# Block 1's context features divided 128 + 64 with the 64 laid out twice, five split products in place of six

## The chip, the cores and the metric

One Trainium2 chip, all 8 cores, each with 4 of the 32 sequences and a copy of every weight. No core speaks with another. The time is the device time of the slowest core in microseconds; lower is better.

## The reference, cut to what matters

Two transformer blocks over x (32, 100, 256), conditioned by a vector (32, 256) and a context (32, 361, 192). Each block has self-attention, cross-attention to the context and an MLP. Block 1's cross-attention, with 16 heads of 64:

```
ctx_n = _ln(context, ca_lnc_w, ca_lnc_b)          # over 192 features, eps 1e-5
k, v = split(ctx_n @ wkv, 2)                      # wkv: 192 x 2048
sim = rope(heads(q)) @ rope(heads(k)).T * 64 ** -0.5
o = softmax(sim) @ heads(v)                       # 100 queries x 361 keys
```

## The kernel before, in words

Features lie on partitions, tokens on columns. The two blocks of a core's four sequences are one stream of attention groups (`Schedule.ORDER`): for each group n TensorE makes its scores, transposes the probabilities of group n-3, takes the dense steps that a timetable written out by hand gives to n, and makes the value products of group n-5 (two groups at once, at every second n). A cross group is one head, a self group four. Every engine goes through its own list in that order and waits on semaphores; nothing is reordered. VectorE makes the maximum of each group, ScalarE its exponentials, both take turns at copying transposed probabilities, and both take the dense steps' results out of PSUM (three banks for dense steps, in turn).

The steps that the change touches, by their names in the timetable, `/block/sequence/part`:

- `ws/1/0/i`, eight of them, in block 0's time: the weights of block 1's keys and values, loaded in four stages (`load_stage`; two weights by two chunks of 96 rows) into one buffer, are divided into a high part, rounded to fp32r (ScalarE, line 798), and a low part, the rest (GpSimd, line 753), both in `ck_split` or `cv_split`. A stage is loaded when GpSimd has read the one before.
- `cst`, `cnm` (VectorE, lines 1009 to 1014 and 1100): the layer norm of a sequence's context, which is loaded with its 361 tokens on partitions in three tiles of 121 (`load_context1`, two DMAs on SP's queue).
- `ct/1/s/c`: TensorE transposes chunk c of 96 features (line 1286), ScalarE applies the norm's weight and bias twice, once plain and once rounded (line 923), VectorE makes the low part (line 1106), all to `ctx_split`.
- `ck/1/s/i`, eight per sequence: the keys of two heads, 128 features of them by 362 tokens. `cv/1/s/i`, six per sequence: the values of eight heads for one tile of 121 tokens, 512 columns. Each is a sum over two chunks of 96 features, and in each chunk over three products of split parts (`SPLIT`: high by high, high by low, low by high), so six products in one PSUM bank, through `accumulate` (line 1188, which records every accumulated product of the kernel, so forms are told by their names):

```python
return accumulate(ps[:, 0:MR], [(ck_split[:, w_, c, i * P:(i + 1) * P], ctx_split[:, x_, c])
                                for c in range(CC) for w_, x_ in SPLIT])
```

Keys then go through rotation (`rotate`: VectorE lines 1056 and 1058, GpSimd lines 726 and 727) and are split again for the scores (`ks`, lines 826 and 1139). Around these steps TensorE has three more kinds of work: cross scores (line 1345, 128 contracted rows by 362 columns, two products), transposes of probabilities (line 1379) and value products (line 1426, results of 64 or 32 features, so 64 or 32 columns of the array). In self groups the scores are products that contract 64 rows (line 1365; in block 1 even groups take rows 0 to 63, odd ones rows 64 to 127). A full fp32 product is recorded as two instructions, an fp32r product as one.

Of the kernel before, what the change touches and what calls it, by code (L numbers as in the profile page):

```python
# [18 lines left out]
ALU = mybir.AluOpType  # L19
# [15 lines left out]
CC = DC // KC  # L35
MP = 121
# [341 lines left out]
def two_blocks(nc, a, out):  # L378
    plan = Schedule()
    NG = len(plan.groups)  # L380
    with ExitStack() as ctx:
# [70 lines left out]
        stage = view(v_start, KC, WIDTH[1])  # L452
# [4 lines left out]
        ctx_in, ctx_whole = view(ctx_start, MP, NM, DC), view(ctx_start + NM * DC, KC, M)  # L457
# [9 lines left out]
        negmax = carve(N, PROBS, SELF_HEADS)  # L467
        sums, rinv = carve(N, SUM_SLOTS, H), carve(N, SUM_SLOTS, H)
        rinv_wide, inverse = carve(N, CW[1] // PARTS[1] * P), carve(P, INVERSE_SLOTS, CW[1] // PARTS[1] * N)
        assert used[0] <= ARENA, used[0]  # L470
        ctx_split = sb("ctx_split", [KC, 2, CC, MR], F32R)
        q_split = sb("q_split", [P, QUERY_SLOTS, 2, QUERY_HEADS, N], F32R)
        ck_split, cv_split = sb("ck_split", [KC, 2, CC, WIDTH[1]], F32R), sb("cv_split", [KC, 2, CC, WIDTH[1]], F32R)
# [35 lines left out]
        def split_weight(i):  # L509

            chunk, part = divmod(i, STAGE_PARTS)
            which, c = divmod(chunk, CC)
            width = WIDTH[1] // STAGE_PARTS
            return (ck_split, cv_split)[which][:, :, c], slice(part * width, (part + 1) * width)
# [24 lines left out]
        def weight(L, name):  # L539
# [5 lines left out]
            *plan.loads, "ctx1", "stage",  # L545
# [58 lines left out]
        with nc.Block() as block:  # L604
            @block.sync
            def _(sp):
# [9 lines left out]
                def load_context1(s):  # L616

                    sp.wait_ge(dense_ready, LIN["ct", 1, s - 1, CC - 1] if s else LIN["cv", 0, SEQS - 1, 1])
                    whole, rest = MCH[-1]
                    load(ctx_in[:, 0:NM - 1, :], a["ctx"][s, 0:whole].rearrange("(t p) d -> p t d", p=MP), "ctx1")  # L620
                    load(ctx_in[0:rest, NM - 1, :], a["ctx"][s, whole:M], "ctx1")

                def load_stage(i):
                    if i:

                        sp.wait_ge(pool_done, POOLS["ws", 1, 0, STAGE_PARTS * i - 1])
                    else:

                        sp.wait_ge(part_ready, plan.part_at[0, "self", 2, 0] + 1)
                    which, c = divmod(i, CC)  # L630
                    load(stage, a["w1_" + ("ck", "cv")[which]][:, c], "stage")
# [26 lines left out]
                load_bias1(0)  # L658
                load_stage(0)
# [30 lines left out]
            def _(pool):  # L690
# [38 lines left out]
                def dense_step(step):  # L729
# [19 lines left out]
                    elif kind == "ws":  # L749
                        dst, cols_ = split_weight(i)  # L750

                        pool.wait_ge(act_done, ACTS[step])
                        nc.gpsimd.tensor_tensor(dst[:, 1, cols_], stage[:, cols_], dst[:, 0, cols_], ALU.subtract).then_inc(pool_done, 1)
# [21 lines left out]
            def _(act):  # L775
# [13 lines left out]
                def dense_step(step):  # L789
# [4 lines left out]
                    if kind == "ws":  # L794
                        _, L, s, i = step
                        dst, cols_ = split_weight(i)
                        act.wait_ge(loaded["stage"], 16 * (i // STAGE_PARTS + 1))
                        return nc.scalar.copy(dst[:, 0, cols_], stage[:, cols_])
# [113 lines left out]
                    if kind == "ct":  # L912
                        if i == 0 and s:

                            act.wait_ge(dense_ready, max(LIN["cv", 1, s - 1, 2 * NM - 1], LIN["ck", 1, s - 1, CW[1] - 1]))
                        if s or i:

                            act.wait_ge(dve_done, DVES["ct", 1, s, i - 1] if i else DVES["ct", 1, s - 1, CC - 1])
                        else:

                            act.wait_ge(dense_ready, LIN["cv", 0, SEQS - 1, 1])
                        for dst in (ctx_whole, ctx_split[:, 0, i, 0:M]):
                            ins = nc.scalar.activation(dst, ps[0:KC, 0:M], ACT.Identity, bias=at["lnc_b"][0:KC, i:i + 1],
                                                       scale=at["lnc_w"][0:KC, i:i + 1])
                        return ins
# [42 lines left out]
            def _(dve):  # L968
# [93 lines left out]
                def dense_step(step):  # L1062
# [29 lines left out]
                    if kind == "cst":  # L1092
                        dve.wait_ge(loaded["ctx1"], 32 * (s + 1))
                        if s == 0:
                            dve.wait_ge(ctx_cleared, 1)
                        return variance([ctx_in[:, t] for t in range(NM)], c_stats, c_mv, c_veps, EPS[1])
# [71 lines left out]
                for h in range(2):  # L1168

                    nc.vector.tensor_scalar(ctx_split[:, h, :, M:MR], spread(at["mask"][0:KC, 0:CC], [KC, CC, 1]), 0.0, None,  # L1170
                                            ALU.mult).then_inc(cleared, 1)
# [13 lines left out]
            def _(pe):  # L1185
# [22 lines left out]
                def dense_step(step):  # L1208
# [74 lines left out]
                    if kind == "ct":  # L1283
                        pe.wait_ge(dve_done, DVES["cnm", 1, s, 0])
                        for t, (m0, mn) in enumerate(MCH):
                            mm = nc.tensor.transpose(ps[0:KC, m0:m0 + mn], ctx_in[0:mn, t, i * KC:(i + 1) * KC], ident[0:mn, 0:mn])
# [8 lines left out]
                    if kind == "ck":  # L1295
                        return accumulate(ps[:, 0:MR], [(ck_split[:, w_, c, i * P:(i + 1) * P], ctx_split[:, x_, c])
                                                        for c in range(CC) for w_, x_ in SPLIT])
                    if kind == "cv":
                        p, t = divmod(i, NM)
                        m0, mn = MCH[t]  # L1300
                        return accumulate(ps[0:mn, 0:BANK], [(ctx_split[:, x_, c, m0:m0 + mn], cv_split[:, w_, c, p * BANK:(p + 1) * BANK])
                                                             for c in range(CC) for w_, x_ in SPLIT])
# [217 lines left out]
```

## Time and profile before

| | |
|---|---|
| time, median of 3 runs | 546.05 us (545.0 to 546.94) |
| the profiled execution: its time, its span on the slowest core | 544.67 us, 542.8 us |
| spans of the 8 cores | 540.5 to 542.8 us |
| mean granted TensorE clock of the cores | 0.949 to 0.959 |
| busy: TensorE, ScalarE, VectorE, GpSimd | 486.5, 342.4, 334.4, 208.3 us |
| context key products (L1188, `ctx_split,ck_split`) | 192, 41.8 us busy |
| context value products (L1188, `cv_split,ctx_split`) | 144, 38.5 us busy |
| self scores (L1365) | 256 instructions, 30.4 us busy |
| DMA | 22.03 MB, mean 41 GB/s |

Products are pipelined: each record reaches from a product's start to its modelled end, and the next has started long before. Busy times and mean durations of TensorE are therefore no prices; the chain of waits and the distances between starts are. The granted clock has two levels, 1.0 and 0.5 of 2.4 GHz; a stretch's figure is the mean of these.

### The profile page before, as it was taken

The page shows a single profiled execution, that of the slowest core. Times are in us where ns is not written, and L with a number is a line of the kernel's source. Part 1 is how long each engine was busy: PE and PEld are TensorE (multiplying, and loading weights), DVE is VectorE, ACT ScalarE, POOL GpSimd, SP SyncE. Part 2 cuts the span into 40 slices and gives each one's busy share as a digit, 9 for nine tenths or more (in the row PEclk, how much of TensorE's full clock was granted, in tenths as well). Part 3 has the DMA queues.
Part 4 walks back from the last instruction along what each step waited for, and adds up shares of the span by engine and source line. Part 5 has one row for each costly group of instructions (what it writes and reads, how often), then busy time and mean ns, then how long its engine had stood idle before and what let it go on. Part 6 is the DMA issues. An engine that isn't in the chain of part 4 may idle for free.

```text
span 542.8 us, 10491 instructions; the slowest of 8 cores (540.5 to 542.8 us)
## 1 busy us (share of the span) xinstructions
PE 486.5 (90%) x3480; PEld 402.3 (74%) x3480; DVE 334.4 (62%) x810; ACT 342.4 (63%) x1043; POOL 208.3 (38%) x250
## 2 busy tenths in 40 slices
PE   2799989999997988989698989999889887999986
PEld 2787768777886855778587777787778777877865
DVE  2323546365634662376788767378798796988640
ACT  1358675466784445666678774668774769677833
POOL 3001132334441554335545249353437334335200
PEclk9969989699999898999989999999989999999998
DMA  7940000832100002000000050000000000000000
GB/s 208 284 174 2 9 31 22 289 118 68 31 1 2 0 1 99 1 3 22 0 2 2 7 177 2 2 0 2 22 2 0 2 1 0 2 2 16 0 2 16
DMA packets 8020, 22.03 MB, mean 41 GB/s; under 512 B 972, under 2 KB 4284, under 8 KB 6560
## 3 DMA queue, kind: packets, MB, share of 16 engines
q1 hardware_dynamic: 7968, 21.36, 12.6%
q8 instruction: 30, 0.49, 0.4%
q14 instruction: 22, 0.18, 0.1%
HBM read 20.95 MB, written 0.41 MB: 39 GB/s over the span
## 4 chain that ended last, share of the span: by engine, by line
PE 61%; DVE 17%; ACT 10%; issue 6%; POOL 2%; DMA 2%; SPq 1%; ACTq 0%; DVEq 0%; POOLq 0%
PE dense L1188 35%; PE features_out L1426 7%; PE score L1345 7%; PE turned L1379 6%; PE score L1365 4%; DVE arena L983 3%; DVE kc L1139 3%; ACT arena L945 2%; DMA arena<-in_w_qkv 2%; DVE q_split L1129 2%; DVE arena L1056 1%; ACT q_split L816 1%; ACT kc L826 1%; DVE arena L1122 1%; DVE arena L991 1%
## 5 line engine op out<-in xcount | busy, mean ns | idle before, releaser
L1188 PE MATMUL dense<-arena 128*128 128x200 f32 (+9 forms) x944 | 211.9, 374 | 20.0 <-ACT arena L793 8.9
L1188 PEld LDWEIGHTS dense<-arena 128*128 128x128 f32 (+5 forms) x944 | 160.7, 198 | 45.8 <-issue 15.9
L945 ACT ACTIVATE arena<-score,arena 100x361 f32<-100x361 f32 (+1 forms) x256 | 114.7, 458 | 84.6 <-DVE arena L983 81.6
L983 DVE TENSOR_REDUCE arena<-score 100x1 f32<-100x361 f32 (+1 forms) x160 | 85.2, 534 | 78.9 <-PE score L1345 45.4
L726 POOL TENSOR_TENSOR arena<-arena 128x361 f32<-128x361 f32 (+1 forms) x56 | 60.0, 1072 | 107.8 <-DVE arena L1058 105.9
L1345 PE MATMUL score<-kc,q_split 128*100 128x362 f32 x256 | 77.1, 384 | 6.8 <-ACT arena L945 4.6
L1379 PE MATMUL turned<-arena 100*121 100x100 f32 (+2 forms) x512 | 80.0, 270 | 0.0
L1379 PEld LDWEIGHTS turned<-arena 100*121 100x121 f32 (+2 forms) x512 | 72.8, 177 | 3.7
L1426 PE MATMUL features_out<-arena 121*64 121x100 f32 (+5 forms) x1024 | 60.0, 261 | 4.2 <-issue 2.7
L1426 PEld LDWEIGHTS features_out<-arena 121*64 121x64 f32 (+5 forms) x1024 | 43.0, 125 | 25.0 <-issue 20.7
L727 POOL TENSOR_TENSOR arena<-arena 128x361 f32<-128x361 f32 (+1 forms) x56 | 59.5, 1063 | 4.4
L955 ACT COPY arena<-turned 121x300 f32<-121x300 f32 (+1 forms) x87 | 37.2, 427 | 36.4 <-PE turned L1379 36.0
L714 POOL TENSOR_TENSOR arena<-arena 100x1 f32<-100x1 f32 (+1 forms) x28 | 17.0, 607 | 96.9 <-DVE arena L1014 91.6
L945 ACT ACTIVATION_READ_ACCUMULATOR arena<-score,arena 100x1 f32 x256 | 52.5, 205 | 0.0
L1345 PEld LDWEIGHTS score<-kc,q_split 128*100 128x100 f32 x256 | 36.2, 173 | 21.0 <-ACT arena L945 7.9
L1139 DVE TENSOR_TENSOR kc<-arena,kc 64x361 fp32r<-64x361 f32 x64 | 43.9, 687 | 6.2 <-ACT kc L826 4.7
L1056 DVE TENSOR_TENSOR arena<-arena 128x361 f32<-128x361 f32 (+1 forms) x56 | 36.2, 647 | 16.8 <-ACT arena L786 16.3
L1188 PE MATMUL dense<-ctx_split,ck_split 96*128 96x362 f32 x192 | 41.8, 355 | 3.4 <-DVE ctx_split L1106 2.7
L742 POOL COPY arena<-arena 100x512 f32<-100x512 f32 (+1 forms) x24 | 13.8, 576 | 71.8 <-DVE arena L1004 35.0
L1188 PE MATMUL dense<-cv_split,ctx_split 96*121 96x512 f32 (+1 forms) x144 | 38.5, 405 | 1.9 <-ACT arena L786 1.9
L1188 PEld LDWEIGHTS dense<-ctx_split,ck_split 96*128 96x128 f32 x192 | 33.3, 198 | 5.1 <-issue 3.0
L826 ACT CAST kc<-arena 64x361 fp32r<-64x361 f32 x64 | 31.4, 490 | 8.3 <-POOL arena L727 7.9
(69 smaller groups left out, 541.8 us busy)
## 6 DMA issues: line engine op xcount, KB each, us to landing
arena<-in_w_f SPq DMA_DIRECT2D x4, 1024.0 KB, 13.3
arena<-in_ctxT SPq DMA_DIRECT2D x4, 270.8 KB, 9.3
arena<-in_wada SPq DMA_DIRECT2D x1, 1024.0 KB, 15.2
arena<-in_wmod SPq DMA_DIRECT2D x1, 1024.0 KB, 17.2
arena<-in_w_q SPq DMA_DIRECT2D x1, 1024.0 KB, 4.8
arena<-in_w_k SPq DMA_DIRECT2D x1, 1024.0 KB, 7.9
arena<-in_w_v SPq DMA_DIRECT2D x1, 1024.0 KB, 10.5
arena<-in_w_o SPq DMA_DIRECT2D x1, 1024.0 KB, 13.1
```

Source lines behind the costliest of these rows:

```text
L726: then_wait(nc.gpsimd.tensor_tensor(runs, runs, repeat(cos[:, 0:n], shape), ALU.mult))
L727: nc.gpsimd.tensor_tensor(dst, dst, swapped[:, ri % ROPE_SLOTS, 0:reps * n], ALU.add).then_inc(pool_done, 1)
L826: ins = nc.scalar.copy(split_keys(s, c)[own, t, 0:M], kc1_raw[own, key_chunk(s, c) % RAW_SLOTS])
L945: ins = nc.scalar.activation(prob[:, n % PROBS, k * keys:(k + 1) * keys], score[0:N, n % SCORE_BANKS, k * keys:(k + 1) * keys], ACT.Exp, b ...
L955: nc.scalar.copy(probT[0:p, n % PROBS, 0:width], turned[0:p, n % TRANSPOSE_BANKS, 0:width])\
L983: nc.vector.tensor_reduce(negmax[:, n % PROBS, 0:heads], score[0:N, n % SCORE_BANKS, 0:heads * keys].rearrange("p (h k) -> p h k", h=heads ...
L1056: then_wait(nc.vector.tensor_tensor(sw.rearrange("p (r n) -> p r n", n=n), dst.rearrange("p (r n) -> p r n", n=n), repeat(sin[:, 0:n], [P, ...
L1139: ins = nc.vector.tensor_tensor(keys[others, t, 0:M], kc1_raw[own, key_chunk(s, i) % RAW_SLOTS], keys[own, t, 0:M], ALU.subtract)
L1188: mm = nc.tensor.matmul(out_, stationary, moving, start=(n == 0), stop=(n == len(pairs) - 1))
L1345: mm = nc.tensor.matmul(score[0:N, n % SCORE_BANKS, 0:MR], split_query(L, s, r)[:, part, head], key, start=part == 0, stop=part == 1)
L1379: mm = nc.tensor.transpose(turned[0:mn, n % TRANSPOSE_BANKS, t * N:(t + 1) * N], prob[:, n % PROBS, m0:m0 + mn], ident[0:N, 0:N])
L1426: mm = nc.tensor.matmul(acc, vals, probs, start=start, stop=stop)
```

## The change

The 192 context features are divided 128 + 64 instead of 96 + 96. The 64 are laid out twice, on partitions 0 to 63 and 64 to 127 of the second chunk: in the context (`ctx_in` has 256 columns per tile, the last 64 features loaded a second time, by two more DMAs per sequence) and in the weights' stage (two DMAs per stage, on 128 partitions). Of the second weight chunk the high part stands in rows 0 to 63 and the low part in rows 64 to 127 of the same slot. So one product of 128 rows makes high by high and high by low of the 64 features, and the fifth, of 64 rows, low by high. The norm's weight and bias get a tile of their own in this layout (`lnc`, four small DMAs of twelve bytes a partition ahead of the first stage). Every key chunk and value tile has five products. Timetable, queues and the other steps stay as they are.

```diff
@@ -449,12 +451,12 @@
         v_self = carve(N, 2, WIDTH[1])
-        stage = view(v_start, KC, WIDTH[1])
+        stage = view(v_start, P, WIDTH[1])
         swapped = carve(P, ROPE_SLOTS, PER_BANK * T)
         ctxT = carve(KC, 2, CC, M)
-        ctx_in, ctx_whole = view(ctx_start, MP, NM, DC), view(ctx_start + NM * DC, KC, M)
+        ctx_in, ctx_whole = view(ctx_start, MP, NM, WIDE), view(ctx_start + NM * WIDE, P, M)
         cos, sin = carve(P, M), carve(P, M)
...
@@ -465,12 +467,13 @@
         negmax = carve(N, PROBS, SELF_HEADS)
+        lnc = carve(P, CC, CC + 1)
         sums, rinv = carve(N, SUM_SLOTS, H), carve(N, SUM_SLOTS, H)
         assert used[0] <= ARENA, used[0]
-        ctx_split = sb("ctx_split", [KC, 2, CC, MR], F32R)
+        ctx_split = sb("ctx_split", [P, 2, CC, MR], F32R)
         q_split = sb("q_split", [P, QUERY_SLOTS, 2, QUERY_HEADS, N], F32R)
-        ck_split, cv_split = sb("ck_split", [KC, 2, CC, WIDTH[1]], F32R), sb("cv_split", [KC, 2, CC, WIDTH[1]], F32R)
+        ck_split, cv_split = sb("ck_split", [P, 3, WIDTH[1]], F32R), sb("cv_split", [P, 3, WIDTH[1]], F32R)
         at, pos = {}, 0
...
@@ -511,7 +514,22 @@
             width = WIDTH[1] // STAGE_PARTS
-            return (ck_split, cv_split)[which][:, :, c], slice(part * width, (part + 1) * width)
+            split, cols_ = (ck_split, cv_split)[which], slice(part * width, (part + 1) * width)
+            low = slice(REST, P) if c else slice(0, P)
+            return split[:, 2 * c, cols_], split[low, 1 + c, cols_], low, cols_
+
+        def split_products(first, second):
+
+            (a_high, a_low, a_rest, a_rest_low), (b_high, b_low, b_rest, b_rest_low) = first, second
+            return [(a_high, b_high), (a_high, b_low), (a_low, b_high), (a_rest, b_rest), (a_rest_low, b_rest_low)]
+
+        def split_context(cols_):
+
+            return [ctx_split[:, 0, 0, cols_], ctx_split[:, 1, 0, cols_], ctx_split[:, 0, 1, cols_], ctx_split[0:REST, 1, 1, cols_]]
+
+        def split_columns(split, cols_):
+
+            return [split[:, 0, cols_], split[:, 1, cols_], split[:, 2, cols_], split[0:REST, 2, cols_]]
...
@@ -617,8 +635,10 @@
                     whole, rest = MCH[-1]
-                    load(ctx_in[:, 0:NM - 1, :], a["ctx"][s, 0:whole].rearrange("(t p) d -> p t d", p=MP), "ctx1")
-                    load(ctx_in[0:rest, NM - 1, :], a["ctx"][s, whole:M], "ctx1")
+                    for at_, width in ((0, DC), (DC, REST)):
+                        tokens = a["ctx"][s, :, DC - width:DC]
+                        load(ctx_in[:, 0:NM - 1, at_:at_ + width], tokens[0:whole].rearrange("(t p) d -> p t d", p=MP), "ctx1")
+                        load(ctx_in[0:rest, NM - 1, at_:at_ + width], tokens[whole:M], "ctx1")
...
@@ -628,7 +648,18 @@
                     which, c = divmod(i, CC)
-                    load(stage, a["w1_" + ("ck", "cv")[which]][:, c], "stage")
+                    w = a["w1_" + ("ck", "cv")[which]]
+                    for rows_, src in ([(slice(REST, P), w[P - KC:KC, 1]), (slice(0, REST), w[P - KC:KC, 1])] if c else
+                                       [(slice(0, KC), w[:, 0]), (slice(KC, P), w[0:P - KC, 1])]):
+                        load(stage[rows_], src, "stage")
+
+                def load_affine():
+
+                    first = sum(n for name, n in COLS[:[name for name, _ in COLS].index("lnc_w")])
+                    affine = a["cols"][:, first:first + 2 * CC]
+                    for rows_, c, src in ((slice(0, KC), 0, affine[0:KC, 0:CC + 1]), (slice(KC, P), 0, affine[0:P - KC, 1:CC + 2]),
+                                          (slice(0, REST), 1, affine[P - KC:KC, 1:CC + 2]), (slice(REST, P), 1, affine[P - KC:KC, 1:CC + 2])):
+                        load(lnc[rows_, c], src, "lnc")
...
@@ -747,10 +779,10 @@
                     elif kind == "ws":
-                        dst, cols_ = split_weight(i)
+                        high, low, rows_, cols_ = split_weight(i)
                         pool.wait_ge(act_done, ACTS[step])
-                        nc.gpsimd.tensor_tensor(dst[:, 1, cols_], stage[:, cols_], dst[:, 0, cols_], ALU.subtract).then_inc(pool_done, 1)
+                        nc.gpsimd.tensor_tensor(low, stage[rows_, cols_], high[rows_], ALU.subtract).then_inc(pool_done, 1)
                     elif kind == "qs":
...
@@ -919,9 +951,10 @@
                             act.wait_ge(dense_ready, LIN["cv", 0, SEQS - 1, 1])
+                        if s == 0 and i == 0:
+                            act.wait_ge(loaded["lnc"], 16 * 4)
                         for dst in (ctx_whole, ctx_split[:, 0, i, 0:M]):
-                            ins = nc.scalar.activation(dst, ps[0:KC, 0:M], ACT.Identity, bias=at["lnc_b"][0:KC, i:i + 1],
-                                                       scale=at["lnc_w"][0:KC, i:i + 1])
+                            ins = nc.scalar.activation(dst, ps[:, 0:M], ACT.Identity, bias=lnc[:, i, CC:CC + 1], scale=lnc[:, i, 0:1])
                         return ins
...
@@ -1090,10 +1123,10 @@
                     if kind == "cst":
-                        dve.wait_ge(loaded["ctx1"], 32 * (s + 1))
+                        dve.wait_ge(loaded["ctx1"], 64 * (s + 1))
                         if s == 0:
                             dve.wait_ge(ctx_cleared, 1)
-                        return variance([ctx_in[:, t] for t in range(NM)], c_stats, c_mv, c_veps, EPS[1])
+                        return variance([ctx_in[:, t, 0:DC] for t in range(NM)], c_stats, c_mv, c_veps, EPS[1])
                     if kind == "cnm":
...
@@ -1283,7 +1316,7 @@
                         for t, (m0, mn) in enumerate(MCH):
-                            mm = nc.tensor.transpose(ps[0:KC, m0:m0 + mn], ctx_in[0:mn, t, i * KC:(i + 1) * KC], ident[0:mn, 0:mn])
+                            mm = nc.tensor.transpose(ps[:, m0:m0 + mn], ctx_in[0:mn, t, i * P:(i + 1) * P], ident[0:mn, 0:mn])
                         return mm
...
@@ -1293,13 +1326,13 @@
                     if kind == "ck":
-                        return accumulate(ps[:, 0:MR], [(ck_split[:, w_, c, i * P:(i + 1) * P], ctx_split[:, x_, c])
-                                                        for c in range(CC) for w_, x_ in SPLIT])
+                        return accumulate(ps[:, 0:MR], split_products(split_columns(ck_split, slice(i * P, (i + 1) * P)),
+                                                                      split_context(slice(0, MR))))
                     if kind == "cv":
                         m0, mn = MCH[t]
-                        return accumulate(ps[0:mn, 0:BANK], [(ctx_split[:, x_, c, m0:m0 + mn], cv_split[:, w_, c, p * BANK:(p + 1) * BANK])
-                                                             for c in range(CC) for w_, x_ in SPLIT])
+                        return accumulate(ps[0:mn, 0:BANK], split_products(split_context(slice(m0, m0 + mn)),
+                                                                           split_columns(cv_split, slice(p * BANK, (p + 1) * BANK))))
                     if kind in ("n1", "n2"):
```

The norm (`cnm`, line 1100) then goes over `ctx_in[:, t]` with 256 columns; its line is unchanged.

## Rows read from the trace of the kernel before

**Rows 1.** The page's engine table: busy us, share of the span, instructions.
```profile
PE 486.5 (90%) x3480; PEld 402.3 (74%) x3480; DVE 334.4 (62%) x810; ACT 342.4 (63%) x1043; POOL 208.3 (38%) x250
```

**Rows 2.** The page's chain that ended last: share of the span by engine.
```profile
PE 61%; DVE 17%; ACT 10%; issue 6%; POOL 2%; DMA 2%; SPq 1%; ACTq 0%; DVEq 0%; POOLq 0%
```

**Rows 3.** By stretch: length; busy PE, PEld, DVE, ACT, POOL; PEclk, DMA, GB/s.
```profile
356.00:404.00 48.00, 43.63 (x319) 35.87 (x317) 40.91 (x102) 34.28 (x100) 19.09 (x21) 0.98 0.03 7
404.00:424.00 20.00, 19.17 (x121) 16.58 (x119) 16.48 (x36) 10.84 (x29) 14.22 (x13) 0.87 0.00 1
424.00:475.00 51.00, 44.66 (x307) 38.18 (x305) 43.44 (x102) 39.31 (x97) 18.78 (x22) 0.97 0.00 1
475.00:505.00 30.00, 28.76 (x190) 23.75 (x191) 24.19 (x58) 21.95 (x59) 13.70 (x15) 1.00 0.03 8
```

**Rows 4.** Groups of instructions by form: key products (busy us, mean ns, idle before).
```profile
L1188 PE MATMUL dense<-ctx_split,ck_split 96*128 96x362 f32 x192 | 41.8, 355 | 3.4 <-DVE ctx_split L1106 2.7 <-ACT arena L911 0.4 <-ACT arena L841 0.2
```

**Rows 5.** The chain that ended last, 342 to 350 us: start, us, what.
```profile
342.37 1.72 PE dense L1188 x4
344.09 0.88 PE score L1365 x8
344.96 0.48 PE turned L1379 x4
345.44 1.03 PE dense L1188 x6
...
347.14 0.87 PE score L1365 x8
...
348.49 0.34 PE dense L1308 x4
348.84 1.41 PE dense L1188 x6
```

**Rows 6.** The chain, 141 to 142.5 us, in block 0's cross-attention.
```profile
141.38 0.50 PE score L1345 x2
...
142.18 0.33 PE score L1345 x2
```

**Rows 7.** TensorE's timeline: two context groups and what follows each.
```profile
253.91 1.25 PE L1188 MATMUL dense<-ctx_split,ck_split 96*128 96x362 f32 x6
255.01 0.50 PE L1345 MATMUL score<-kc,q_split 128*100 128x362 f32 x2
...
490.84 1.54 PE L1188 MATMUL dense<-cv_split,ctx_split 96*121 96x512 f32 x6
492.32 0.74 PE L1426 MATMUL features_out<-arena 121*64 121x100 f32 x12
```

**Rows 8.** The chain, 379 to 503 us: context norm and context groups on it.
```profile
379.39 0.41 DVE arena L1091
...
380.01 0.66 DVE arena L1100 x2
...
444.12 1.70 DVE arena L1100 x3
...
476.55 2.40 PE dense L1188 x12
...
502.55 1.01 PE dense L1188 x6
```

**Rows 9.** Busy time by stretch: 8 us at mostly the lower clock.
```profile
402.00:410.00 8.00, 7.62 (x37) 6.95 (x36) 6.37 (x14) 4.63 (x13) 4.19 (x4) 0.57 0.01 3
```

**Rows 10.** ScalarE's timeline around the third weight stage.
```profile
136.37 0.62 ACT L798 CAST cv_split<-arena 96x512 fp32r<-96x512 f32 x1 [0.36 <-DMA arena<-in_w_cv]
137.53 0.56 ACT L945 ACTIVATE arena<-score,arena 100x361 f32<-100x361 f32 x1 [0.54 <-DVE arena L983]
```

**Rows 11.** Timelines of SP and VectorE: the first context's loads and first reading.
```profile
204.88 42.20 SPq L608 DMA_DIRECT2D arena<-in_ctx  x4
...
216.00 0.83 DVE L1009 BATCH_NORM_STATS2 arena<-arena 121x6 f32<-121x192 f32 x3
```

More of the change, by code:

```diff
@@ L35 @@
 CC = DC // KC
+REST = DC - P
+WIDE = P + 2 * REST
 MP = 121
@@ L544, in two_blocks @@
         loaded = {name: sem(f"{name}_loaded") for name in (
-            *plan.loads, "ctx1", "stage",
+            *plan.loads, "ctx1", "stage", "lnc",
             "rows1_0", "rows1_1", "rows1_2", "w1_q", "w1_k", "w1_v", "w1_o", "w1_cq", "w1_co", "w1_f1", "w1_f2",
@@ L658, in _ @@
                 load_bias1(0)
+                load_affine()
                 load_stage(0)
@@ L795, in dense_step @@
                         _, L, s, i = step
-                        dst, cols_ = split_weight(i)
-                        act.wait_ge(loaded["stage"], 16 * (i // STAGE_PARTS + 1))
-                        return nc.scalar.copy(dst[:, 0, cols_], stage[:, cols_])
+                        high, _, _, cols_ = split_weight(i)
+                        act.wait_ge(loaded["stage"], 32 * (i // STAGE_PARTS + 1))
+                        return nc.scalar.copy(high, stage[:, cols_])
                     if kind in ("b1", "b2"):
@@ L1168, in _ @@
                 for h in range(2):
-                    nc.vector.tensor_scalar(ctx_split[:, h, :, M:MR], spread(at["mask"][0:KC, 0:CC], [KC, CC, 1]), 0.0, None,
+                    nc.vector.tensor_scalar(ctx_split[:, h, :, M:MR], spread(at["mask"][:, 0:CC], [P, CC, 1]), 0.0, None,
                                             ALU.mult).then_inc(cleared, 1)
```

## The prediction, made before the changed kernel was seen or run

> **What bounds the kernel now.** I read the page's engine table and its chain shares first. TensorE is busy 90% of the span [rows 1], and 61% of the chain that ends last is TensorE work against 17% VectorE and 10% ScalarE [rows 2]. Then the table by stretches, over the part where block 1's context work runs (250 to 505 us) [rows 3]: TensorE is full from 404 to 424 and from 475 to 505 (19.2 of 20, 28.8 of 30 us), but from 356 to 404 and from 424 to 475 VectorE is about as full (40.9 of 48, 43.4 of 51), and there the chain runs mostly over VectorE and ScalarE. So a microsecond of TensorE is worth a microsecond in some stretches and nothing in others. Last, the chain laid over TensorE's order of work, to see which context products lie on it and what follows each.
>
> The profiled execution took 544.67 us (span 542.8, 1.9 around it); the median of the three runs is 546.05, 1.4 above. I make the sum against the first and add it to the second.
>
> **What a pass costs.** A key chunk (`ck`) is six products of 362 columns, a value tile (`cv`) six of 512. By form one key product lasts 355 ns [rows 4], but products overlap, so that is no price. The chain has it: six key products take 1.03 us, 0.17 each; six value products 1.41 us, 0.235 each [rows 5]. Rows of the array are free: the score products contract 128 rows over the same 362 columns and take 0.33 us for two, 0.165 each [rows 6], so 128 in place of 96 costs nothing. There are 4 x 8 = 32 key chunks and 4 x 6 = 24 value tiles: one pass less is 32 x 0.17 + 24 x 0.235 = 11.1 us of TensorE. Of the stretches with these products, about 17 key chunks and 9 value tiles lie on the chain, whole or nearly (a pair of both at 476.55 with 2.40 us, the last at 502.55 [rows 8]); the others are off it. So the pure cut on the path is 17 x 0.17 + 9 x 0.235 = 5.0 us at most.
>
> **What the fifth pass costs besides.** The last of the five has 64 rows, in both operands. The trace has one kind of 64-row product, the self-attention scores (line 1365), and around it something shows. Eight of these instructions take 0.87 us although an instruction with 100 moving columns otherwise takes 0.34 / 4 = 0.085 [rows 5]: 0.87 - 0.68 = 0.19 us too much. Four transposes behind them take 0.48 where 0.34 is due: 0.14 too much. The same lies at the products with a narrow output (line 1426, 64 or 32 columns of the array): two scores behind them take 0.50 us, two scores behind a full-array transpose 0.33 [rows 6], 0.17 too much. So each change of the array's shape costs 0.14 to 0.19 us, in either direction. It isn't the upper half of the array that does it: in block 1 the groups take turns, one reads rows 0 to 63, as the new pass does, the next rows 64 to 127, and two that follow one another have 0.88 and 0.87 [rows 5].
>
> The Trainium skill, TensorEngine Tiling (Array Packing), section Tiling Modes, says that changing the mode, not just the tile, drains TensorE, and that a contraction of 64 rows is 2x row tiling; the trace agrees with 0.14 to 0.19 us per change. By a reading without that rule the new kernel would be 4.6 us faster (the first rival). The same skill, TensorE: Matmul & The Clock Gate, section LDWEIGHTS, has the load of weights go by their columns, which with 128 columns would put some 0.02 us on the 0.17 of 100.
>
> I take 0.19 for going into the 64-row pass (the row of exactly that change; its weights have 100 columns, the new ones 128 or 121, so it may be 0.20), and 0.17 for coming out (between 0.14 and 0.19). What follows the group decides the rest, read from TensorE's order of work, [rows 7] for one of each kind:
> - a full-array product follows (21 key chunks, 16 value tiles): in and out are both new. Key: -0.17 + 0.19 + 0.17 = +0.19. Value: -0.235 + 0.36 = +0.125.
> - the narrow products of line 1426 follow (9 and 7): a change was there already. Key +0.02, value -0.045.
> - the 64-row scores follow (2 and 1, as behind 348.84 in [rows 5]): the change only moves ahead. -0.17 and -0.235.
> Over all: 21 x 0.19 + 9 x 0.02 - 2 x 0.17 = +3.8, and 16 x 0.125 - 7 x 0.045 - 0.235 = +1.5: TensorE gets 5.3 us longer, not 11 shorter. On the chain lie, of these, 12 + 4 + two halves of the key chunks and 4 + 4 + 1 of the value tiles: 2.28 + 0.08 - 0.17 + 0.50 - 0.18 - 0.2 = +2.3 us. Two of the groups on the chain run at the half clock (402 to 410 us has 0.57 [rows 9]), where I double the price: +0.3.
>
> The 3.0 us that are off the chain stand where VectorE or ScalarE is late next, 0 to 3.0 us; but TensorE is at 44 of 51 and 44 of 48 us there, its slack is short, and products that come later feed just those engines. I take a third: +1.0.
>
> **The rest of the change.** The normalisation of the context (line 1100) goes over 256 columns, not 192: twelve instructions. In the chain two of them take 0.66 us, 0.33 each, and the like instruction of line 1091 with its 256 columns 0.41. So +0.08 to 0.09 each, and five lie on the chain (two at 380.01, three at 444.12 [rows 8]): +0.45 us, between 0 and 12 x 0.09 = 1.1. The transposes put out 128 rows, not 96; 100x128 to 100 columns is 0.085 at line 1308 [rows 5], so nothing. The ScalarE, VectorE and GpSimd steps (`ct`, `ws`) keep their columns and get more partitions or fewer, which the rows don't charge for: nothing.
> DMAs on SP's queue: the four small loads of the affine columns stand before the first weight stage, which waits for a part of the third sequence's self-attention anyway; nothing. The context comes in four transfers for two, its second part in runs of 256 bytes; the first of the four sequences is the tightest, issued at 204.88 and first read at 216.00 [rows 11], so 11 us are free: nothing, and if the cover went, 1 to 2 us once. The weight stages grow by a third and are two transfers. One is waited for: at 136.37 ScalarE stood 0.36 us, and the next exponential waited 0.54 for VectorE anyway [rows 10]; a landing 0.5 to 1 us later eats that. 0 to 0.5, taken as 0.
>
> Sum: 2.3 + 0.3 + 1.0 + 0.45 = +4.05: 548.7 for the profiled execution, 550.1 us for the median.
>
> **Rivals.** (1) Not slower: the 64-row pass runs without a change of shape, or the drain lies hidden under its long stream of 362 or 512 columns. Then -5.0 + 0.45 = -4.55, 541.5 us. For it: the 64-row rows of the trace have only 100 columns. Against: the 64-row scores at 344.09 stand right behind a stream of products with 512 columns (342.37, four in 1.72 us), and take 0.88 all the same [rows 5]. Chance 0.12.
> (2) The price is real but mostly under waits: in the VectorE stretches nothing comes through, and of the 0.36 per group only about 0.2 counts. Then key groups are +0.03 and value groups -0.035 on the path, with line 1100 about +0.5: within 1.5 of 546.5 us. For it: over half of the groups are off the chain. Against: the two full stretches and 250 to 310. Chance 0.15.
> (3) Worse: no slack at all, the whole 5.3 comes through, and a stretch at the half clock more. One such stretch, as from 402 to 410 us, costs up to 8 x (1 - 0.57) = 3.4 us [rows 9], of which I take two thirds, 2.3. It would come where TensorE waits most, from 424 to 475. 5.3 + 0.45 + 2.3 = +8: 554 us. Chance 0.13.
> The forecast itself, 0.60, is 547.7 to 552.5: from only the chain's share (2.3 + 0.3 at the low prices) to all of it.
>
> **How the numbers follow.** What this kernel's measurement can tell from no change is about 0.3%, 1.6 us. Faster is rival 1 and the lower edge of the second: 0.13. Same is the most of rival 2: 0.14. Slower is the forecast, rival 3 and a rest: 0.73. The range leaves out rival 1 and half of rival 3: 544.0 to 554.0. The likeliest case alone is 547.7 to 552.5.
>
> **What would show it.** Right: 56 products fewer; five key products in the chain with about 0.2 us more than 5 x 0.17 and the score behind them at 0.50 for two, not 0.33; the 64-row product's start late behind its predecessor. TensorE's busy time about as before or higher. Line 1100 at some 0.41 each. No new wait for `in_ctx`; at most one more for `in_w_cv`. Wrong: five key products in 0.86 us and the score behind them in 0.33. Then the step that fails is the price of the change of shape, and rival 1 holds. If that price shows and the time doesn't move, it is the part taken to lie on the path.

## The result, and the profile after

The changed kernel takes 550.86 us in the median of five runs (549.08 to 551.73), the kernel before, on the same chip, 546.94 (545.0 to 549.15): ratio 1.007 with a 95% interval of 1.0036 to 1.0105. A second series of both gave 1.0076 (1.0049 to 1.0103). The change makes the kernel slower by 3.9 us, less than one per cent but clear of the noise; 550.1 us and +4.05 were forecast. In two of the three series of experiments below most cores had a mean granted clock near 0.91 in place of 0.95, in the kernel before as well, and its times were 2% longer, so each ratio there is against the kernel before in its own series.

The page of the kernel after, engine table and chain shares (its slowest core, span 549.1 us), to be read against [rows 1] and [rows 2]:

```profile
PE 491.9 (90%) x3424; PEld 392.2 (71%) x3424; DVE 333.6 (61%) x810; ACT 343.4 (63%) x1043; POOL 209.0 (38%) x250
...
PE 66%; DVE 15%; ACT 9%; issue 6%; POOL 2%; DMA 2%; SPq 1%; ACTq 0%; POOLq 0%; DVEq 0%
```

TensorE has 56 products fewer (3424 for 3480) and is busy 5.4 us longer; its share of the chain goes from 61 to 66%. VectorE, ScalarE and GpSimd are busy as before. The passes went, and the time between them grew. (Busy times of pipelined products are modelled, so this is a hint and no price.)

The groups by form, the counterpart of [rows 4] (busy us, mean ns of one, idle before):

```profile
L1221 PE MATMUL dense<-ctx_split,ck_split 128*128 128x362 f32 x128 | 30.8, 364 | 2.7 <-DVE ctx_split L1139 2.0 <-ACT arena L943 0.4 <-ACT arena L873 0.2
L1221 PE MATMUL dense<-ctx_split,ck_split 64*128 64x362 f32 x32 | 14.2, 444 | 0.0
...
L1221 PEld LDWEIGHTS dense<-ctx_split,ck_split 64*128 64x128 f32 x32 | 6.1, 189 | 7.8 <-issue 7.8
...
L1133 DVE TENSOR_SCALAR arena<-arena 121x256 f32<-121x256 f32 x12 | 5.2, 488 | 0.0
```

The products of 64 rows last 444 ns, 80 more than those of 128 rows with the same columns, and the weight loads ahead of them stood 7.8 us in all with nothing to wait for that the profile shows ("issue"), 0.24 us each; ahead of the four times as many loads with 128 rows it was 4.8 us in all. So the weight load of a 64-row product starts late.

The chain of the kernel after (start, us, what), the counterpart of [rows 5, 6, 8]:

```profile
256.53 1.06 PE dense L1221 x5
257.59 0.51 PE score L1378 x2
258.10 0.30 PE turned L1412 x3
258.39 1.37 PE dense L1221 x5
...
354.81 1.21 PE dense L1221 x5
356.02 0.62 PE score L1398 x7
```

Five key products take 1.06 us where six took 1.03, five value products 1.37 where six took 1.41, and the two scores behind a key chunk take 0.51, as behind a narrow product, not 0.33. Over the stretches of [rows 3] (length, busy PE, PEld, DVE, ACT, POOL, granted clock, DMA, GB/s; the work has moved by some microseconds, so they are to be compared in the large):

```profile
356.00:404.00 48.00, 45.32 (x336) 35.05 (x334) 38.53 (x96) 36.74 (x110) 20.42 (x23) 1.00 0.03 9
404.00:424.00 20.00, 16.97 (x102) 12.92 (x101) 18.15 (x41) 11.27 (x30) 13.92 (x13) 1.00 0.01 1
424.00:475.00 51.00, 45.55 (x297) 36.20 (x295) 40.17 (x97) 39.83 (x97) 18.52 (x22) 0.93 0.01 1
475.00:505.00 30.00, 29.49 (x178) 21.52 (x178) 24.04 (x58) 19.93 (x54) 11.54 (x13) 1.00 0.00 1
```

From 356 to 404 and from 424 to 475 us TensorE is fuller than before (45.3 and 45.6 us for 43.6 and 44.7) and VectorE emptier (38.5 and 40.2 for 40.9 and 43.4). Whether that costs time these rows don't say, for the same window now holds other work. The distance between two fixed points of the work says it. VectorE takes the maximum of each of the 160 attention groups once and in order, so the maxima can be counted and compared between kernels. Four of them, the 79th, 97th, 109th and 121st, on the slowest core before and after:

```profile
240.15 0.52 DVE L983 TENSOR_REDUCE arena<-score 100x1 f32<-100x361 f32 x1
293.44 0.53 DVE L983 TENSOR_REDUCE arena<-score 100x1 f32<-100x361 f32 x1 [0.17 <-PE score L1345]
348.52 0.55 DVE L983 TENSOR_REDUCE arena<-score 100x4 f32<-100x400 f32 x1
387.99 0.53 DVE L983 TENSOR_REDUCE arena<-score 100x1 f32<-100x361 f32 x1
```
```profile
242.32 0.52 DVE L1016 TENSOR_REDUCE arena<-score 100x1 f32<-100x361 f32 x1
298.03 0.53 DVE L1016 TENSOR_REDUCE arena<-score 100x1 f32<-100x361 f32 x1 [0.21 <-PE score L1378]
354.46 0.56 DVE L1016 TENSOR_REDUCE arena<-score 100x4 f32<-100x400 f32 x1
393.58 0.53 DVE L1016 TENSOR_REDUCE arena<-score 100x1 f32<-100x361 f32 x1
```

The distances, as the median of the eight cores of a profile (in brackets their range, where it is over 0.5 us); the last column is the experiment with 128 rows, below:

| maxima | where in the kernel before | before | after | fifth product on 128 rows |
|---|---|---|---|---|
| 79th to 97th | 239 to 292 us | 53.3 | 55.8 | 53.3 |
| 97th to 109th | 292 to 349 | 57.4 (55.1 to 58.1) | 56.4 | 55.8 (54.9 to 56.8) |
| 109th to 121st | 349 to 389 | 39.5 | 39.1 | 39.0 |
| 121st to 145th | 389 to 476 | 87.1 (86.6 to 88.1) | 87.3 (87.3 to 89.5) | 86.2 (85.2 to 87.5) |
| 145th to 160th | 476 to 519 | 43.5 | 44.5 | 42.1 |

The changed kernel loses 2.5 us between 239 and 292 us and 1.0 after 476. Between 349 and 389 us, where the chain runs mostly over VectorE and ScalarE, it loses nothing (39.1 for 39.5).

### The profile page after: what moved, and what is told of

Read it like the earlier page. It is cut to its first block, busy times and chain, and to the rows that moved or that the text cites. A ratio compares the mean times of both kernels' runs of the same rounds, so it can differ in the third digit from the quotient of the medians.

```text
span 549.1 us, 10395 instructions; the slowest of 8 cores (545.4 to 549.1 us)
## 1 busy us (share of the span) xinstructions
PE 491.9 (90%) x3424; PEld 392.2 (71%) x3424; DVE 333.6 (61%) x810; ACT 343.4 (63%) x1043; POOL 209.0 (38%) x250
## 4 chain that ended last, share of the span: by engine, by line
PE 66%; DVE 15%; ACT 9%; issue 6%; POOL 2%; DMA 2%; SPq 1%; ACTq 0%; POOLq 0%; DVEq 0%
PE dense L1221 39%; PE score L1378 7%; PE features_out L1459 7%; PE turned L1412 7%; PE score L1398 4%; DVE arena L1016 3%; ACT arena L978 2%; DVE kc L1172 2%; DMA arena<-in_x 2%; DVE q_split L1162 2%; ACT arena L881 1%; ACT q_split L848 1%; PE dense L1285 1%; DVE arena L1042 1%; DVE arena L1024 1%
## 5 line engine op out<-in xcount | busy, mean ns | idle before, releaser
L1221 PE MATMUL dense<-arena 128*128 128x200 f32 (+9 forms) x944 | 215.5, 379 | 21.2 <-ACT arena L825 9.1
L1221 PEld LDWEIGHTS dense<-arena 128*128 128x128 f32 (+5 forms) x944 | 163.2, 201 | 48.2 <-issue 17.5
L1016 DVE TENSOR_REDUCE arena<-score 100x1 f32<-100x361 f32 (+1 forms) x160 | 85.2, 535 | 79.8 <-PE score L1378 43.2
L1378 PEld LDWEIGHTS score<-kc,q_split 128*100 128x100 f32 x256 | 34.4, 170 | 22.4 <-issue 9.4
L1221 PE MATMUL dense<-ctx_split,ck_split 128*128 128x362 f32 (+1 forms) x160 | 42.8, 380 | 2.7 <-DVE ctx_split L1139 2.0
L1089 DVE TENSOR_TENSOR arena<-arena 128x361 f32<-128x361 f32 (+1 forms) x56 | 35.1, 626 | 15.1 <-ACT arena L818 14.5
L1221 PE MATMUL dense<-cv_split,ctx_split 128*121 128x512 f32 (+3 forms) x120 | 38.3, 432 | 1.5 <-ACT arena L818 1.5
L1221 PEld LDWEIGHTS dense<-ctx_split,ck_split 128*128 128x128 f32 (+1 forms) x160 | 27.4, 194 | 12.6 <-issue 10.9
```

What stands on the lines that cost most here:

```text
L1016: nc.vector.tensor_reduce(negmax[:, n % PROBS, 0:heads], score[0:N, n % SCORE_BANKS, 0:heads * keys].rearrange("p (h k) -> p h k", h=heads ...
L1089: then_wait(nc.vector.tensor_tensor(sw.rearrange("p (r n) -> p r n", n=n), dst.rearrange("p (r n) -> p r n", n=n), repeat(sin[:, 0:n], [P, ...
L1221: mm = nc.tensor.matmul(out_, stationary, moving, start=(n == 0), stop=(n == len(pairs) - 1))
L1378: mm = nc.tensor.matmul(score[0:N, n % SCORE_BANKS, 0:MR], split_query(L, s, r)[:, part, head], key, start=part == 0, stop=part == 1)
```

## The experiments

Two theories. S: the change of the array's shape, into the 64-row product and out of it, costs more than the pass it saves. L: the layout costs it (a norm over 256 columns, more DMAs, wider weight stages), whatever the last product's rows.

**The fifth product on 128 rows.** Rows 64 to 127 of both operands are filled anyway.

```diff
-            return [..., ctx_split[0:REST, 1, 1, cols_]]
+            return [..., ctx_split[:, 1, 1, cols_]]
-            return [..., split[0:REST, 2, cols_]]
+            return [..., split[:, 2, cols_]]
```

> The changed kernel with the fifth product on all 128 rows: rows 64 to 127 of both operands are there already (low context, low weights), so the product only gains low by low. Theory S (the change of the array's shape, 0.36 us in and out per group, eats the pass that is saved): no shape changes at the context groups any more, so the pure cut of 5.0 us on the chain less 0.45 for the wider norm: 4.5 us under the kernel before, about 542.4, ratio to before 0.992, and some 8 us under the changed kernel. Rival L (the layout costs it: the norm over 256 columns, the added DMAs, the wider stages; the rows of the last pass don't matter): as the changed kernel, ratio 1.005 to 1.009.

Measured: 0.9853 (0.9729 to 0.9976). Faster than before, but with a wide interval, so it was run again beside the changed kernel.

> The kernel of e1_rows128 once more (fifth product on all 128 rows), now beside the changed kernel: theory S 4.5 us under the kernel before, ratio 0.992 (0.989 to 0.995), 8 us under the changed kernel. Rival L (the layout is what costs): 1.005 to 1.009, as the changed kernel.

> The changed kernel itself, beside the next kernel on the same chip: ratio 1.007 as before (1.004 to 1.011). Both theories the same.

Measured: 542.57 us against 547.59 for the kernel before, ratio 0.9926 (0.9898 to 0.9954); the changed kernel in the same series 551.51, ratio 1.0076 (1.0049 to 1.0103). By the medians this version is 5.0 us under the kernel before and 8.9 under the changed kernel, by the ratios 4.1 and 8.2 (8 were expected). So the number of rows of one product in five, two slices of an access pattern, is worth 8 to 9 us, and this version beats both kernels. The layout stays in it: L falls. Its chain (start, us, what):

```profile
255.11 0.86 PE dense L1221 x5
255.97 0.33 PE score L1378 x2
...
351.26 1.18 PE dense L1221 x5
352.44 0.87 PE score L1398 x8
...
420.34 1.19 PE dense L1221 x5
421.53 0.33 PE score L1378 x2
```

Against the kernel after, a key chunk costs 0.20 us less (0.86 for 1.06) and the scores behind it 0.18 less (0.33 for 0.51); a value tile 0.18 less (1.19 for 1.37). These are the way in and the way out, each for itself.

**Six full-row products in the new layout.** The rest of the change without the saved pass.

```diff
-            return [(a_high, b_high), (a_high, b_low), (a_low, b_high), (a_rest, b_rest), (a_rest_low, b_rest_low)]
+            return [(a_high, b_high), (a_high, b_low), (a_low, b_high), (a_low, b_low), (a_rest, b_rest), (a_rest_low, b_rest_low)]
```

(on top of the kernel with 128 rows)

> As e1_rows128, with a sixth full-row product again (low by low of the first 128 features): everything of the change is there but the saved pass and the 64 rows. Theory S: the kernel before plus the wider norm, +0.45 us (0 to 1.1), ratio 1.000 to 1.002. Rival L: slower than the changed kernel by a pass on top, ratio 1.010 or more.

Measured: 1.0006 (0.9955 to 1.0057). The centre is where S puts it, and L's 1.010 lies outside; whether the norm costs 0 or 1 us, this interval can't tell.

**The kernel before with its sixth product on 64 rows.** Only the shape changes are added.

```diff
+        def rows_of(c, w_):
+            return ROWTILE if (c, w_) == (CC - 1, SPLIT[-1][0]) else KC
-                        return accumulate(ps[:, 0:MR], [(ck_split[:, w_, c, i * P:(i + 1) * P], ctx_split[:, x_, c])
+                        return accumulate(ps[:, 0:MR], [(ck_split[0:rows_of(c, w_), w_, c, i * P:(i + 1) * P], ctx_split[0:rows_of(c, w_), x_, c])
```

(and the same for the value tiles)

> The kernel before, whose sixth product contracts 64 rows in place of 96 (the last 32 features' low weights by high context aren't computed): no pass saved, no layout changed, only the shape changes added. Theory S: 37 groups with 0.36 us and 16 with 0.19, 16.4 us of TensorE, of which on the chain 16 x 0.36 + 8 x 0.19 = 7.3 and of the rest up to all: 7 to 12 us over the kernel before, ratio 1.013 to 1.022. Rival L: 0, ratio 1.000.

> The kernel of e2_before64 once more (the kernel before with the sixth product on 64 rows; the last 32 features' low weights by high context aren't computed), since the first look had a wide interval: theory S 7 to 12 us over the kernel before, ratio 1.013 to 1.022.

Measured: 1.0306 (1.0077 to 1.0534) the first time, with a single execution of this kernel behind it; the second time medians of 576.81 and 559.28 us, without a ratio. The centre is above what S gave, its interval covers it. Two cores of the first profile had a granted clock of 0.960, so they can be laid beside the kernel before (540.5 to 542.8 us, 0.949 to 0.959) from its own profile:

```profile
core 6: 547.9 us, clock 0.960
core 7: 551.2 us, clock 0.960
```

They are 5 to 11 us longer. The second series has one whole die at 0.954 to 0.960, its four cores at 547.9 to 554.7 us (551.9 in the mean); 20 cores of such dies of the kernel before, in the same series, have 542.1. That is 10 us more, where 7 to 12 were expected: a product with a third fewer rows makes this kernel slower. On the chain of core 6 a key chunk of six products took 1.22 us, 0.19 more than in [rows 5]:

```profile
346.78 1.22 PE dense L1192 x6
348.00 0.67 PE features_out L1430 x12
```

**The fifth product on 96 rows.** It tells the array's shape from the number of rows.

```diff
-            return [..., ctx_split[0:REST, 1, 1, cols_]]
+            return [..., ctx_split[0:96, 1, 1, cols_]]
-            return [..., split[0:REST, 2, cols_]]
+            return [..., split[0:96, 2, cols_]]
```

> The changed kernel with the fifth product on 96 rows (rows 64 to 95 add a part of low by low). Theory S: what costs is the array's shape, and 96 rows were full shape in the kernel before; so as with 128 rows, ratio 0.9926 (0.990 to 0.996), no late start at the fifth product. Rival W (any product with fewer rows than its neighbours costs, by the rows that are missing): about half way between, 0.998 to 1.001.

Measured: 0.9918 (0.9874 to 0.9963), as with 128 rows; W's 0.998 lies outside. Its form and its chain:

```profile
L1221 PE MATMUL dense<-ctx_split,ck_split 96*128 96x362 f32 x32 | 10.9, 342 | 0.0
```
```profile
348.69 0.87 PE dense L1221 x5
349.56 0.88 PE score L1398 x8
```

Here 32 missing rows cost nothing (342 ns for one, 0.87 us for five); 64 rows is another shape. The Trainium skill, TensorEngine Tiling (Array Packing), section Tiling Modes, says that a change of the tiling mode drains TensorE; the traces agree, with 0.20 us more going into the 64-row product of a key chunk and 0.18 coming out. That 96 rows among 128 are no such change is what this run shows.

**The 64-row product in the middle.** Fourth of five instead of last.

```diff
-            return [..., (a_low, b_high), (a_rest, b_rest), (a_rest_low, b_rest_low)]
+            return [..., (a_low, b_high), (a_rest_low, b_rest_low), (a_rest, b_rest)]
```

> The changed kernel with the 64-row product fourth and the full-row one of the last 64 features fifth. Theory S counts the changes of shape: now every one of the 56 groups has its way in and its way out inside, also the 16 that narrow products follow (their own change comes on top, +0.17 each, 8 of them on the chain: +1.4) and the 3 that 64-row scores follow (+0.36 each, half on the chain: +0.5). So 2 us over the changed kernel, 1 to 4, ratio to before about 1.011. If the price were only for a 64-row product as such, or for being last before the results are taken out: as the changed kernel or less, 1.005 to 1.007.

Measured: 1.0134 (1.0101 to 1.0168), 3.2 us over the changed kernel of the same series by the ratios, in the upper part of what S gave (1 to 4). Its chain:

```profile
254.08 1.25 PE dense L1221 x5
255.33 0.34 PE score L1378 x2
255.67 0.30 PE turned L1412 x3
```

Now both ways lie inside the group: 1.25 for five, 0.39 over the 0.86 without, and the scores behind are back at 0.34. The price goes by crossings, not by where the product stands.

**Key chunks or value tiles alone.** The other kind gets 128 rows.

```diff
-                                                                      split_context(slice(0, MR))))
+                                                                      split_context(slice(0, MR), REST)))
```

(`REST` rows as a parameter of `split_context` and `split_columns`, 128 without it; for the second kernel at the `cv` call)

> Only the key chunks keep the 64-row product; the value tiles have 128 rows. Theory S against the kernel with 128 rows everywhere (0.9926): 12 key chunks on the chain at 0.36 us and 4 at 0.19 make 5.1 us, so ratio 1.002 (0.998 to 1.005). A theory in which the price went by the weights' or moving columns instead of by groups would give the value tiles the larger part.

> Only the value tiles keep the 64-row product; the key chunks have 128 rows. Theory S: 4 value tiles on the chain at 0.36 us and 4 at 0.19 make 2.2 us over the 0.9926, so ratio 0.997 (0.994 to 1.000); it and e6_ck64 together make up the 8.2 us between the changed kernel and the one with 128 rows.

Measured: key chunks alone 1.0008 (0.9956 to 1.0059), 0.8 to 0.9% or 4.5 to 5 us over the kernels with 128 and 96 rows (5.1 were expected), with intervals about half a per cent wide to either side. Value tiles alone gave no ratio; the two cores of its profile with a granted clock near 0.96:

```profile
core 6: 541.6 us, clock 0.959
core 7: 539.2 us, clock 0.956
```

beside 534.3 to 541.7 us of the full-row kernel. Whole dies with all four cores at 0.93 or more give both shares from one series, thinly: in the mean 539.1 us with 96 rows (4 cores), 544.5 with the key chunks alone (4 cores) and 542.2 with the value tiles alone (16 cores). That makes 5.4 and 3.1 us, where 5.1 and 2.2 were expected; four cores of one kernel differ by several microseconds, so only the order of the two is safe: the key chunks carry the larger part.

**Four products.** What is a pass worth where no shape changes?

```diff
-            return [..., (a_low, b_high), (a_rest, b_rest), (a_rest_low, b_rest_low)]
+            return [..., (a_low, b_high), (a_rest, b_rest)]
```

(on top of the kernel with 128 rows)

> As e1_rows128, with the fifth product left out (low context by high weights of the last 64 features, part of the keys and values, isn't computed): four full-row products. It measures what a pass is worth where no shape changes. Theory S with the chain as read: another 11.1 us off TensorE, at most 5.0 of it on the chain, so 3 to 5 us under e1_rows128, ratio to before 0.983 to 0.987. If VectorE has taken the chain over by then: under 2 us.

> The kernel of e4_four once more (four full-row products; the low context by high weights of the last 64 features isn't computed): if a pass is worth what the chain says, 3 to 5 us under e1_again, ratio 0.983 to 0.987; if VectorE has the chain by then, under 2 us below it.

Measured: 0.9894 (0.9725 to 1.0062), and in the better series 0.9921 (0.9896 to 0.9947): 542.83 us beside 542.57 with five products. By the price of a pass 56 of them are 11.1 us of TensorE, and they bring nothing that these intervals (some 1.4 us to either side) can show. The stretch from 250 to 505 us of the profiles of before, five full-row products and four, in this order:

```profile
250.00:505.00 255.00, 233.71 (x1599) 194.93 (x1598) 201.01 (x480) 178.53 (x488) 120.58 (x125) 0.97 0.04 13
```
```profile
250.00:505.00 255.00, 228.14 (x1549) 190.29 (x1548) 200.98 (x479) 178.98 (x489) 121.39 (x126) 0.95 0.04 14
```
```profile
250.00:505.00 255.00, 222.70 (x1513) 183.19 (x1511) 202.14 (x483) 180.26 (x496) 122.11 (x126) 0.94 0.04 14
```

TensorE's busy time falls by 5.6 and 5.4 us, VectorE's stays at 201 to 202. The granted clocks of 0.97, 0.95 and 0.94 are those of one core each. Over the eight cores the same stretch has 0.97 six times and 0.95 twice in the kernel before, 0.97 and 0.95 four times each with five products, and 0.94 seven times and 0.96 once with four. So a fall shows from five to four, and not surely from six to five. The die medians over the whole execution (0.954 and 0.958 in the kernel before), first five full-row products, then four:

```profile
die 0 (median of its cores): 539.9 us, clock 0.951
die 1 (median of its cores): 538.5 us, clock 0.955
```
```profile
die 0 (median of its cores): 538.7 us, clock 0.941
die 1 (median of its cores): 539.0 us, clock 0.943
```

Two things are shown: leaving out the fifth pass gains nothing, and with four TensorE stands at the lower clock for longer. What takes the gain back is not shown, for no run held the clock while a pass went, but the cores' own clocks and spans speak for the clock. Over the dies of this series with all cores at 0.93 or more, five products have a mean clock of 0.955 and a mean span of 537.6 us (48 cores), four have 0.946 and 538.1 (72 cores). Within either kernel a core whose mean clock is 0.01 lower takes 3.7 to 4.0 us longer. Taken at the same clock, four products are then about 3 us faster (an estimate from these fits), and the 0.009 less of clock costs about as much.

## Why the prediction came out, step by step, and where its steps missed

- **The price of a change of shape**, read from self scores and narrow products as 0.14 to 0.19 us: 0.19 going in and 0.17 coming out were taken, 0.20 and 0.18 measured for key chunks (after against the full-row kernel), 0.18 going in for a value tile. This step held, and it carries the result: it turned 5 us faster into 4 us slower.
- **128 rows cost what 96 do**: the five products of 128 rows take 0.86 us, 0.17 each, the value products 1.19, 0.24 each. This held.
- **TensorE 5.3 us longer**: its busy time rose by 5.4. Busy times of pipelined products are no clean measure, so the sign can be taken from it and not the size; that the two numbers are so near is luck.
- **What lies on the path**: +2.3 on the chain, +0.3 for the half clock, +1.0 for a third of the rest, in the stretches where VectorE is late. The total was near (8 to 9 us between the changed and the full-row kernel, 8.6 by my terms: 4.05 + 4.55), and the key chunks' part too. The parts were not. From the 79th maximum on, over all the context work, the changed kernel takes 3.0 us more than the kernel before (283.5 for 280.5 in the mean of the cores): +2.5 up to the 97th and +1.0 after the 145th, where the chain runs mostly over TensorE, and 0.0 from the 109th to the 145th (126.7 us in both), which hold the two stretches where the +1.0 was to come through. (The rest, -0.6 from the 97th to the 109th, is within what the cores of the kernel before differ by.) So the +1.0 isn't seen where it was put, and more came where the chain runs over TensorE than the 2.6 that were taken for it. Another 1.1 us of the difference between the two profiles is there ahead of the context work, half of it before the first maximum (at 27.8 us in place of 27.2 in the median, with 26.1 to 28.3 over the cores of the kernel before). Whether that is the layout or only these executions stays open. So the mechanism was right, and that the sum came out within 0.2 us is in part luck.
- **Self scores that follow a 64-row product**: mis-sized. I let the change of shape only move ahead, -0.235 us for a value tile. In the chain after, group and scores take 1.21 + 0.62 = 1.83 where [rows 5] has 1.41 + 0.87 = 2.28: -0.45. For a key chunk it is -0.33, not -0.17 (0.96 + 0.62 at 340.77 for 1.04 + 0.87). In TensorE's timeline of the kernel after, the 64-row product and the first score product start together:

```profile
355.69 0.48 PE L1221 MATMUL dense<-cv_split,ctx_split 64*121 64x512 f32 x1
355.69 0.41 PE L1398 MATMUL score<-arena 64*100 64x100 f32 x2
```

  The change's product reads rows 0 to 63. The scores that follow it so belong to the groups 105, 109 and 111, counted from 0, all odd, and these read rows 64 to 127. All three start together with the product ahead of them (at 341.40, 355.69 and 363.37). Two products of 64 rows on different halves of the array can thus run at once; a pair on the same half doesn't occur here. It concerns 3 of 56 groups.
- **The norm over 256 columns**: mis-sized. +0.45 us was taken, five instructions by 0.09. On the chain three of them take 1.83 us for 1.70 in [rows 8] and two 0.73 for 0.66:

```profile
385.52 0.73 DVE arena L1133 x2
...
447.84 1.83 DVE arena L1133 x3
```

  That is +0.2. The 0.09 came from a comparison of 0.33, the distance between two overlapping instructions, with 0.41, the duration of a single one; by their own records the twelve last 0.45 us each in the mean before and 0.49 after.
- **DMAs**: no wait for the context's loads shows; one for a weight stage does, as said, but longer. ScalarE stood 1.32 us before it, not 0.36 [rows 10], and the exponential behind it followed at once, so the cover of 0.54 us was used up:

```profile
139.45 0.62 ACT L830 CAST cv_split<-arena 128x512 fp32r<-128x512 f32 x1 [1.32 <-DMA arena<-in_w_cv]
139.97 0.56 ACT L978 ACTIVATE arena<-score,arena 100x361 f32<-100x361 f32 x1
```

  Over the eight cores this wait was 0.24 to 0.88 us before and is 1.09 to 2.12 after. What it costs is seen from the 43rd to the 49th maximum: 11.1 us on all cores before, 11.1 to 11.9 after, and nothing on the slowest core. The term was taken as 0, with up to 0.5 allowed; on one core it reached 0.8. The full-row kernel has the same wait (1.8 us on its slowest core).
- **The rivals**: that the drain is hidden (541.5 us) is excluded by the chain; what its time described is the full-row kernel, which came out at 542.6. That waits hide it was to leave the kernel within 1.5 us of 546.5, at most 2.0 over the kernel before; both series exclude that, closely, with lower ends of 2.0 and 2.7 us. Its idea that nothing comes through where VectorE is late was the better one for 349 to 389 us. The third rival, +8 us with one more stretch at the half clock, lies outside both intervals (5.7 us and 5.6 at most).

## What to carry to other kernels

Before a product is cut to 64 rows, look at the shape of its neighbours: a lone one among full ones costs a way in and a way out, here 0.38 us against the 0.17 to 0.24 of the pass that was saved. Where the other rows of the operands hold finite data that does no harm to the sum, contract all 128; 96 were as good here, and nothing between 64 and 96 was run. And price a pass of TensorE by the chain and not by its own time: the sixth was worth 4 to 5 us with its layout, the fifth nothing. A total that comes out is no proof of its parts; distances between fixed points of the work show in which stretch the time stands.

## What the runs showed of the hardware that was not expected

- A product of 96 rows among products of 128 is free (0.87 us for five), one of 64 rows costs 0.20 us going in and 0.18 coming out with 362 columns, and 0.18 going in with 512: the long stream doesn't hide it.
- Two 64-row products on different halves of the rows start together, even from different accumulations (355.69 us in the kernel after, and twice more).
- With four products per group in place of five the mean granted clock fell from 0.955 to 0.946, and 11 us less work of TensorE brought no time. From six to five it didn't fall (0.954 and 0.955 over the whole execution).
- Where the mean granted clock was near 0.91 the traces show a level between 0.5 and 1.0: in the kernel with six full-row products core 3 stands at 0.81 in every window of 2 us from 240 to 260 us. The lower level in the profile of the kernel before is 0.5 (404 to 408 us).
